# A network of eight blocks on one core: four engines share the seams of the state-space stage, and three fillers, a memset and two weight loads move

### Which function is being tuned?

```python
xn = x * rsqrt(mean(x * x) + EPS) * norm_w
x_inner, z = split(einsum('bld,ed->ble', xn, in_proj_w))
xc = silu(conv(x_inner, conv_w) + conv_b)              # 4 taps, each channel by itself
x_ssm = einsum('bld,ed->ble', xc, x_proj_w)            # 16 B, 16 C, 1 delta
dt = softplus(x_ssm[..., -1:] * dt_w[:, 0] + dt_b)
A = -exp(A_log)
def step(h, inp):                                      # over the 512 tokens of a sequence
    dt_t, B_t, C_t, u_t = inp
    h = exp(dt_t[..., None] * A) * h + (dt_t * u_t)[..., None] * B_t[:, None, :]
    return h, sum(h * C_t[:, None, :], -1) + D_param * u_t
y = scan(step) * silu(z)
return einsum('ble,de->bld', y, out_proj_w) + residual
```

### What was edited?

In A0 the query weights of the third and fourth head are loaded at the beginning, into memory of the still unused probability tile. GpSimd makes a low part of the input after each half of the high part, and counts it on `s_wl`; ScalarE's counts on `s_wh` rise likewise.

In M2 the raw delta comes out of the same product as B and C, as a 33rd row, and one product with a matrix that is one in that row spreads it over the partitions; the copies go by sequence. ScalarE makes the convolution's first product, and Abs and Exp of the delta straight from the raw delta, and in the second half also the scaled delta (Identity). GpSimd makes the last addition and the multiplication by u of the first of two tiles, VectorE those of the second. In the second half VectorE's plus one is an operation of two tensors with a column of ones. VectorE scales four of the eight token tiles of state 0. The gate of the second half is projected in the first seam and lies in the convolution's tiles, that of the first half between the halves; SiLU of all four stands behind the last decay. At the end the gate multiplication of the first half comes first, then the skip term and gate of the second; the output product runs in three parts, over channel tiles 0 and 1, tile 2 and tile 3, into banks 4 to 7.

The filler products at M2's start and at F2's start go, and 14 filler products stand behind the gate's projection in the first seam. `clear_v` waits for A3's turned input instead of F2's end.

The diff, cut to its core:

```diff
@@ A0: SyncE, ScalarE, GpSimd @@
-                sp.dma_start(wq0[u][:], src).then_inc(s_wq0[u], 16)
+                dst = wq_next0[u] if early(i, 2) and i else wq0[u][:]
+                sp.dma_start(dst, src).then_inc(s_wo0 if early(i, 2) and i else s_wq0[u], 16)
-            pool.wait_ge(s_wh, 1)
             for k in range(KT):
-                pool.tensor_tensor(x_low0[:, k, :], xnT[:, k, :], x_high0[:, k, :].bitcast(F32), ALU.subtract)
+                pool.wait_ge(s_wh, k + 1)
+                pool.tensor_tensor(x_low0[:, k, :], xnT[:, k, :], x_high0[:, k, :].bitcast(F32), ALU.subtract).then_inc(s_wl, 1)
+            for u in range(2):
+                pool.wait_ge(s_wh, KT + u + 1)
+                pool.tensor_tensor(w_low0[u][:], wq_next0[u], w_high0[u][:].bitcast(F32), ALU.subtract).then_inc(s_wl, 1)
@@ M2: TensorE @@
-                busy_until_normalised(7, 6, s_norm, 6 * TT, 2)
...
+                        mm = pe.matmul(bank[b][0:XROWS], xpT[:, c], u2[:, c, b * SEQ:(b + 1) * SEQ], start=(c == 0), stop=(c == CT2 - 1))
...
+                    pe.matmul(bank[2 + b], dt_row[:], bcd[:, b * SEQ:(b + 1) * SEQ], start=True, stop=True).then_inc(s_ssm_mm, 1)
...
+                for c in range(2):
+                    project(CT2 + 2 + c, 4 + 2 * c, s_z_mm)
+                keep_busy(1, 14)
...
+                for c in range(4):
+                    open_sums(4 + c)
+                pe.wait_ge(s_y5, 4)
+                out_product((0, 1), False)
+                pe.wait_ge(s_y5, 7)
+                out_product((2,), False)
                 pe.wait_ge(s_y5, 8)
-                token_major(outT, u2, 0, CT2, s_o5_mm)
+                out_product((3,), True)
@@ M2: GpSimd, ahead of each half's states @@
+                    pool.wait_ge(s_sp_arg, POSITIVE[half])
+                    pool.wait_ge(s_sp_fn, LOGARITHM[half])
+                    pool.tensor_tensor(dt2[:, 0], tmp2[1][:, 0], tmp2[2][:, 0], ALU.add).then_inc(s_const, 1)
+                    pool.wait_ge(s_const, 3 + 2 * half)
+                    pool.tensor_tensor(du2[:, 0], dt2[:, 0], u2[:, 2 * half], ALU.mult).then_inc(s_const, 1)
@@ M2: ScalarE @@
+                        act.mul(u2[:, c].rearrange("p (b s) -> p b s", b=BATCH), xi2[c % 2][:, :, 0:SEQ], conv_w[:, c, 0:1]).then_inc(s_in, 1)
...
+                        act.activation(du2[:, c], dt_raw[:], ACT.Abs, scale=col_b("L2_attn_dt_w", m), bias=col_b("L2_attn_dt_b", m)
+                                       ).then_inc(s_sp_fn, 1)
+                        act.wait_ge(s_sp_fn, EXPONENT[half][c] - 1)
+                        act.activation(du2[:, c], du2[:, c], ACT.Exp, scale=-1.0).then_inc(s_sp_fn, 1)
...
+                        act.activation(tmp2[1][:, c], tmp2[0][:, c], ACT.Ln).then_inc(s_sp_fn, 1)
...
+                    copy_input(half, 0)
+                    decay_of(half, 0, 0)
+                    copy_input(half, 1)
+                    act.wait_ge(s_bc, BATCH + 1)
                     scale_input(half, 0, 0)
-                    scale_input(half, 0, 1)
+                    decay_of(half, 0, 1)
                     scale_input(half, 1, 0)
@@ M2: VectorE @@
+                        if half:
+                            dve.wait_ge(s_scan, 2 * STATE - 1 + c)
+                            ins = dve.scalar_tensor_tensor(t1[:, c], du2[:, c], 1.0, ones_col[:].broadcast_to([P, TOK]), ALU.add, ALU.mult)
+                        else:
+                            ins = dve.tensor_scalar(t1[:, c], du2[:, c], 1.0, None, ALU.add)
...
+                        ch.step(dve.scalar_tensor_tensor(t3[:, c], t1[:, c], -1.0, du2[:, c], ALU.add, ALU.subtract))
...
+                        return dve.scalar_tensor_tensor(t3[:, c], dt2[:, c], 0.0, t3[:, c], ALU.max, ALU.subtract)
...
+                    dve.tensor_tensor(dt2[:, 1], t2[:, 1], t3[:, 1], ALU.add).then_inc(s_dt, 1)
+                    dve.wait_ge(s_dt, half + 1)
+                    dve.tensor_tensor(du2[:, 1], dt2[:, 1], u2[:, 2 * half + 1], ALU.mult).then_inc(s_du, 1)
...
+                    for j in range(ST, TT):
+                        ins = dve.tensor_scalar(duB[:, 0, j, :], duT[:, j, :], bc_cols[:, j, 0:1], None, ALU.mult)
@@ F2, TensorE; A3, GpSimd @@
-                busy_until_normalised(8, 6)
-                pool.wait_ge(s_res, ADDED["f2"])
+                pool.wait_ge(s_xT1, 10)
```

More of the change, by code:

```diff
@@ L156, in build @@
         probT = w.take("probT", [P, CAUSAL])
+        wq_next0 = [prob[:, u * KT * DH0:(u + 1) * KT * DH0].rearrange("p (k d) -> p k d", k=KT) for u in range(2)]
         nmax = w.take("nmax", [P, ST])
@@ L1819, in _ @@
             for k in range(KT):
-                act.copy(x_high0[:, k, :], xnT[:, k, :])
-            with act.Fori(1, HEADS0 // 2) as i:
+                act.copy(x_high0[:, k, :], xnT[:, k, :]).then_inc(s_wh, 1)
+            for u in range(2):
+                split_query(1, u)
+            with act.Fori(2, HEADS0 // 2) as i:
                 for u in range(2):
```

249 lines of the change are left out of this document (148 added, 101 removed).

### What does the profiler show before the change?

How to read it: one execution, slowest core, us unless ns; L and a number is a source line. 1 busy time by engine, 2 the same in 40 slices (tenths; PEclk the granted TensorE clock), 3 DMA queues, 4 the chain that set the end, 5 groups by cost and what they waited for, 6 DMA issues and landing times. The chain is left out here.

```text
span 1749.1 us, 20715 instructions
## 1 busy us (share of the span) xinstructions
PE 1553.9 (89%) x7567; PEld 1070.9 (61%) x7567; DVE 996.0 (57%) x1821; ACT 625.2 (36%) x1221; POOL 335.3 (19%) x249
## 2 busy tenths in 40 slices
PE   6999999999999748989883969899878899988998
PEld 4777777777767424747773345455565455556887
DVE  4766666622323788234443689999335677645444
ACT  1233333300121231202120379698243355543222
POOL 3100000001303102031004139479262000000000
PEclk9999999999899879989996969999999999999999
DMA  5200000402322200024443013122000233101211
GB/s 172 76 13 19 12 13 17 126 1 55 126 69 73 102 0 1 0 79 136 141 161 99 0 50 107 62 78 92 16 0 8 61 101 101 31 1 38 61 61 60
DMA packets 94430, 105.76 MB, mean 60 GB/s; under 512 B 13925, under 2 KB 78041, under 8 KB 94222
## 3 DMA queue, kind: packets, MB, share of 16 engines
q1 hardware_dynamic: 91278, 96.39, 17.9%
q0 software_dynamic: 3072, 8.30, 1.5%
HBM read 83.65 MB, written 14.81 MB: 56 GB/s over the span
## 5 line engine op out<-in xcount | busy, mean ns | idle before, releaser
L958 POOL TENSOR_TENSOR m_state_c<-m_state,m_c 128x1024 f32<-128x1024 f32 x64 | 152.0, 2376 | 103.8 <-DVE m_state L2673 86.3
L2673 DVE TENSOR_TENSOR_SCAN m_state<-m_decay,psum 128x512 f32<-128x512 f32 x128 | 149.0, 1207 | 15.0 <-POOL m_state_c L958 9.7
L2784 DVE TENSOR_REDUCE a_max_pieces<-psum 128x4 f32<-128x512 f32 (+2 forms) x176 | 107.8, 639 | 51.6 <-PE psum L1641 29.9
L2082 ACT ACTIVATE a_probT<-psum 128x512 f32<-128x512 f32 (+1 forms) x176 | 97.3, 558 | 89.2 <-PE psum L1668 85.9
L1523 PE MATMUL psum<-m_state_c,ident 128*128 128x512 f32 x256 | 123.3, 605 | 2.3 <-POOL m_state_c L958 2.3
L1052 PE MATMUL psum<-ones_bf,ident_bf 128*128 128x512 bf16 x399 | 97.2, 402 | 23.3 <-DVE var_eps L2168 6.0
L906 POOL TENSOR_TENSOR rstd<-var_eps,half_neg 128x4 f32<-128x4 f32 x18 | 20.2, 1120 | 439.1 <-DVE var_eps L2168 439.1
L2025 ACT ACTIVATE m_b_inputT<-m_dtuT,m_bcT 128x256 f32<-128x256 f32 x224 | 95.3, 496 | 2.6 <-PE psum L1515 2.3
L2388 DVE TENSOR_TENSOR f_h<-f_silu,psum 128x512 f32<-128x512 f32 (+1 forms) x46 | 31.4, 685 | 100.7 <-ACT f_silu L1862 99.9
L1052 PEld LDWEIGHTS psum<-ones_bf,ident_bf 128*128 128x128 bf16 x399 | 39.9, 103 | 76.2 <-issue 9.9
L1515 PEld LDWEIGHTS psum<-ident,m_b_inputT 128*128 128x128 f32 x512 | 59.8, 147 | 43.4 <-DVE m_state L2673 36.7
(11 more groups left out here) (412 smaller groups left out, 3368.5 us busy)
## 6 DMA issues: line engine op xcount, KB each, us to landing
f_fc<-in_L_ffn_fc_w_dram SPq DMA_DIRECT2D x16, 1024.0 KB, 7.6
m_c<-m_c_rows SPq DMA_DIRECT2D x32, 512.0 KB, 3.5
f_share<-f_share_rows SPq DMA_DIRECT2D x32, 256.0 KB, 3.2
f_out_rows<-f_out SPq DMA_DIRECT2D x16, 256.0 KB, 2.2
f_slot_rows<-f_out SPq DMA_DIRECT2D x1, 2560.0 KB, 9.6
f_rows_in<-f_slot_rows SPq DMA_DIRECT2D x10, 256.0 KB, 3.0
wq<-in_L_attn_Wq_dram SPq DMA_DIRECT2D x16, 128.0 KB, 2.2
wkv<-in_L_attn_Wk_dram SPq DMA_DIRECT2D x16, 128.0 KB, 2.2
```

The costliest lines, as they stand in the source:

```text
L958: pool.tensor_tensor(hc2[c][:], h2[c][:], c_wide[v][:].rearrange("p (b s) -> p b s", b=BATCH), ALU.mult).then_inc(s_hc, 1)
L2082: act.activation(probT3[n % 2][:, PROB3[i]:PROB3[i] + wide], bank[TURNED3[at % 3]][:, 0:wide], ACT.Exp).then_inc(s_exp3, 1)
L2673: ins = dve.tensor_tensor_scan(h2[c][:, b], dec2[c][:, b], bank[4 + 2 * c + b], 0.0, ALU.mult, ALU.add)
L2784: dve.tensor_reduce(max_of3[n % 2][:, int(diagonal), t_, heads[0]:heads[-1] + 1], o, AX.X, ALU.max).then_inc(s_max3, 1)
```

### How long did it take before?

| what | us |
|---|---|
| median of 3 runs (lowest to highest) | 1750.91 (1749.23 to 1751.59) |
| the profiled execution | 1750.82 |
| its span, first to last instruction | 1749.1 |
| PE busy | 1553.9 (89%) |
| DVE busy | 996.0 (57%) |
| ACT busy | 625.2 (36%) |
| POOL busy | 335.3 (19%) |
| M2's first half of states, first scan | 1029.22 |
| M2's second half of states, first scan | 1138.42 |
| M2's output product, start | 1237.00 |

### What was predicted before the run?

The prediction took seams, where TensorE waits for chains over other engines, as deciding an edit's worth. Gains of 7.0 + 3.6 + 0.9 + 0 + 7.2 + 1.1 = 19.8 us from 1750.8 gave 1731.0, range 1724.0 to 1736.0.

### What happened to the run time?

New time over old: 0.9883, so faster.

| | kernel before | changed kernel |
|---|---|---|
| median of the runs compared, us | 1750.07 (1748.65 to 1751.59) | 1731.03 (1722.85 to 1734.42) |
| the same in a later comparison, us | 1749.6 (1745.6 to 1760.85) | 1728.58 (1723.77 to 1739.51) |
| profiled execution, us (span) | 1750.82 (1749.1) | 1734.42 (1732.7) |
| mean granted clock in it | 0.946 | 0.940 |

The ratio is 0.9883, with an interval from 0.9857 to 0.9909; in the later comparison 0.9878, from 0.9842 to 0.9914. The forecast was 1731.0. The sum came out because its large terms were right and its misses, of up to 2.4 us, happened to cancel. That forecast and median agree to 0.03 us is luck: the same kernel's median in the later comparison is 2.4 lower. One mechanism that the prediction had as a rival went both ways in profiles of kernels that do the same work up to that place.

What follows compares the result with a forecast made beforehand.

Steps and rivals of the forecast that it cites:

- A0: First attention's query projections: 4.84 us of TensorE idle time and 2.2 of slow products go; gain 7.0, bounds 6 to 7.
- M2's start: First projection of M2: fillers go, but the blocked 64-value scaling still holds VectorE's turned input; gain 0.3.
- First seam: M2, convolution to first scan: shorter way to raw delta, GpSimd and VectorE alternating; 3.6 including M2's start, bounds 1.5 to 5.
- Second seam: M2, between the halves of 16 states: gain 0.9 if the ones column takes the port, 3.2 if not.
- Tail: M2's end: gates ready early, output product opens on the first two channel tiles; gain 7.2, 8.3 if GpSimd goes first.
- F2: F2's start: filler goes, but the third high part still waits for GpSimd's clearing, longer; gain nothing.
- A3: A3's start: the value tile's clearing moves off the layer norm and no longer holds VectorE's scaling; 1.1, bounds 0.7 to 1.5.
- The fourth rival: M2's state loop locks in badly, VectorE's scaling caught behind GpSimd's product in every state: 57 us more, 1788; chance 0.03.
- The lock turns: M2's start: VectorE's small scaling gets the port before GpSimd's addition; 4.2 us less, 1726.8; chance 0.19.
- A load in front: First seam: Abs needs a table load too, or the load comes early; 1.3 either way, 1729.7 or 1732.3; chance 0.10.
- The M2 seams give nothing: M2's seams: table loads, the lock and a cold clock eat the earlier start; gain 15.3, 1735.5; chance 0.11.

Runs made afterwards that it cites:

- lock_softplus_vector: Changed kernel with a GpSimd wait fixing M2's start, and both operations on each seam's first softplus tile moved from GpSimd to VectorE; 1718.67 us.
- lock_stacks: Changed kernel with a GpSimd wait fixing M2's start, and two of A3's four key stacks cleared behind M2's last state product; 1707.38 us.
- all_three: lock_stacks with both operations on each seam's first softplus tile also moved from GpSimd to VectorE, as in lock_softplus_vector; 1707.17 us.
- three_plain_one: all_three with VectorE's plus one in the second seam as a plain one-input operation instead of one with a column of ones; 1706.78 us.

### Why the prediction came out

- **A0, 7.0.** 8.0 in the stages: 5.3 up to the first split product, nearly all idle time, 1.9 of slow products behind it, as worked out (4.84 and 2.2), and 0.8 more over the rest of A0. Of this F0 gave back 2.4, which no row of before could show. Input landed 1.0 earlier; all twelve profiles with the A0 edit have it earlier (14.26 to 15.45 for 15.90 and 15.96), and why is open.
- **M2's start, 0.3.** 0.24, with the small operation at 4.41, "near 4.5" as forecast. The step assumed that the order on the port belongs to the program; the profiles without the wait speak against it.
- **First seam, 3.6 with the start.** 2.9. The load falls between Abs and Exp, and the alternation came operation by operation: GpSimd's product 43.9 us behind the first projection (forecast 44.2), VectorE's last at 46.2 (46.6). The term that was mis-sized is the last one: from GpSimd's product to the scan 10.3 instead of 9.3. The prediction took 1.25 off for three scalings that went to VectorE. They were not on the path: from ScalarE's first scaling to the scan it is 3.83 (1017.25 to 1021.08), where it was 4.10 (1025.12 to 1029.22). TensorE begins to turn the scaled tiles back 1.85 behind the first scaling in both, and before it did so while ScalarE still scaled the others. So 0.27 is to be taken off, not 1.25, and 7.12 + 3.45 - 0.27 is the 10.3. The lower clock is no part of this miss: the second tile's turning products, which lie in the 7.12, took 1.97 before, and those behind GpSimd's product 1.94 here.
- **Second seam, 0.9.** 1.6. The column does take the port, as assumed: the second of the two additions was held (4.57 for the pair). But GpSimd's addition was put behind three operations of VectorE and needs only the first two; it started 6.96 behind the last scan, not 8.4. From GpSimd's product to the scan it is 9.46 here, near the 9.3 by luck: the first turning products ran at the higher clock (1.07), which made up for the term that was mis-sized above.
- **Tail, 7.2.** 7.4; 6.33 from the last scan to the output product, for about 6.5.
- **F2, nothing.** The wait is longer, as forecast (11.08). The stage lost 1.5, behind that wait, where the clock rose later.
- **A3, 1.1.** 1.7, above the bound of 1.5. VectorE's scaling no longer waits for the memset: its eight take 2.83 instead of 4.24 (at 1337.42 before), which is 1.4, and TensorE turns along with it. The other 0.3 is F2's end, which comes that much sooner behind the last low part.
- **Not in the sum:** the second 16 states take 1.3 less, the first 0.3 more, and A3's attention 0.9 more. The fourth rival, a badly locked loop, did not come; what made these differences was not tested.
- **The rivals.** *The lock turns* had 0.19 as a fixed state of the changed kernel. It looks like a draw with a price of 4.2 to 4.5, met in two of six profiles without the wait, and in neither of the two of the changed kernel. It is worth more than the 4.2 that was set, for the projection behind it no longer runs at the lower clock: from there to the scan it is another 2 to 3 less. *A load in front* fell with the row at 997.79, where the Trainium skill's page ScalarE: Activation LUTs, section Table sets, is borne out: Abs needed no load of its own. *The M2 seams give nothing* fell with the stages, though its reason was half right: moving a tile to GpSimd gave nothing. What the seams gained came, by the rows, from the shorter way to raw delta and from the earlier end of the chain; no run takes these apart. Without GpSimd M2 would have gained 3 to 4 more.

The Trainium skill, SBUF — State Buffer, section Who interferes with whom, calls VectorE's and GpSimd's port an exclusive lock, which the instruction that is issued first holds to its end. The overlaps shown here bear that out (3.25 for 1.23, 3.48 for two of 0.69, 4.41 for 0.19), and so do the two outcomes at M2's start. What it means for a chain shows in lock_softplus_vector, which is faster with one engine than with two.

### What carries over to other kernels?

Where two engines share a port, work given to the second one in a dependent chain is not parallel; count the overlaps, and let one engine do it while the other is idle. Where an operation of some 0.2 us may be caught behind a long one by 0.1 us, add a wait that fixes the order; it took 4.4 us off the median, and the six times spanned 8.3 us instead of 15.7. When a filler or an edit is hidden by a later wait, go for that wait: GpSimd's clearing at F2's start, moved into idle time, was worth 13.6 us, as much as all edits to M2 together (12.9 in the table), and lock_stacks, all_three and three_plain_one, at 1707, beat both kernels.

### What did the runs show of the hardware?

- Which of two engines gets the port can change between executions where their starts lie 0.1 us apart: six profiles of kernels with the same order of work gave both outcomes, two of them with the same program up to there on the same chip.
- A longer idle time of TensorE can cost twice, in waiting and in slower products behind it: 2.9 of waiting at the tail brought 2.6 more in slow products, and in F2 ScalarE's wait of 1.13 instead of 11.08, behind which TensorE waits, gave 13.6, not 10.
- The same kernel's times go with the granted clock: before from 1745.6 at 0.946 to 1760.85 at 0.938. M2's stages repeat within 0.05 us in two profiles of a kernel; M1 and F1 differ by 3.6.
- ScalarE waited up to 9.6 us in F0 for nothing that the core's own records show, in all profiles but the first of before; only in some is it on the path.
